# A graph network's summing pass on a ring of PSUM banks, and half of a filtered pass's one-hot columns made by ScalarE

### What is the reference?

```python
def _L1_gnn_ref(x, i, j, rbf, Wf1, bf1, Wf2, bf2, Wl, bl, gamma, beta):
    Wxh = x @ Wl.T + bl
    f_ij = silu(rbf @ Wf1.T + bf1) @ Wf2.T + bf2
    agg = segment_sum(f_ij * Wxh[j], i, num_segments=12500)
    ...
def _L2_gnn_ref(x, edge_index, W1, b1, W2, b2):
    agg = segment_sum(x[src], dst, num_segments=12500)
    h = relu((x + agg) @ W1 + b1)
    return h @ W2 + b2

x = layernorm(x + L0(x, L0_gnn_W, edge_weight, src, dst))
x = layernorm(x + L1(x, src, dst, edge_attr_64, ...))     # filtered pass
x = layernorm(x + L2(x, stack([src, dst]), ...))          # summing pass
x = layernorm(x + L3(x, stack([src, dst]), ...))          # read pass, not filtered
```

### Which lines change?

In the summing pass a piece is now two cells, that is one PSUM bank; gathers run six pieces ahead round seven banks, the eighth holds the sums, and ScalarE copies the banks of a round in three operations of 3, 2 and 2 banks. The messages lie in a ring of seven too, the counters count pieces, and `hot` is made two groups ahead. In the filtered pass VectorE makes the lower half of `hot`, and ScalarE the upper half: the absolute value of (row - 128 - partition), then relu(1 - that). The eight PSUM banks are one tensor now.

```diff
@@ sum_pass
+        RING = 7
+        LEAD_PIECES = RING - 1
+        PIECES = HALF
+        COPIES = ((0, 3), (3, 5), (5, 7))
-                msg = [sbe(f"msg{b}", [P, CG, PARTS, D], BF16) for b in range(2)]
-                got = psb[0:BANKS]
+                msg = sbe("msg", [P, RING, 2, PARTS, D], BF16)
+                total = psb[RING][:, 0:2 * VW]
+                def first_of(p):
+                    return [c // CG for c in (2 * p, 2 * p + 1) if c % CG == 0]
+                def pieces_to(g):
+                    return (g * CG + CG - 1) // 2 + 1
@@ vector
                         def first(w, g):
-                            wait(dve, x_got, w, (g - 1) * BANKS, GW * BANKS)
+                            wait(dve, x_got, w, pieces_to(g - 2), PIECES)
                         def second(w, g):
-                            wait(dve, x_sum, w, g - 1, GW)
+                            wait(dve, x_sum, w, pieces_to(g - 2), PIECES)
                         def body(w, start, last):
                             for g in range(GW):
                                 if g == 0 and not start:
                                     summed(w - 1)
+                                if g + 2 < GW:
+                                    first(w, g + 2)
+                                elif not last:
+                                    first(w + 1, g + 2 - GW)
+                                if g + 1 < GW:
+                                    second(w, g + 1)
+                                elif not last:
+                                    second(w + 1, 0)
@@ tensor
+                        def gather(w, p):
+                            for g in first_of(p):
+                                wait(pe, x_hot, w, g + 1, GW)
                                 settle(pe)
+                            for k in range(2):
+                                c = 2 * p + k
+                                i = pe.matmul(psb[p % RING][:, k * VW:(k + 1) * VW], hot[c // CG % 2][:, c % CG, :],
+                                              tab3[:, c, :, :].rearrange("p k d -> p (k d)"), start=True, stop=True)
+                            i.then_inc(x_got.sem, 1)
+                        def scatter(w, p):
+                            if p % RING in (lo for lo, hi in COPIES):
+                                hi = [hi for lo, hi in COPIES if lo == p % RING][0]
+                                wait(pe, x_msg, w, p - p % RING + hi, PIECES)
+                                settle(pe)
+                            for g in first_of(p):
+                                wait(pe, x_sel, w, g + 1, GW)
+                                settle(pe)
+                            if p == 0:
                                 wait(pe, x_acc, w, 0, 1)
...
+                        def body(w, last):
+                            for p in range(PIECES):
+                                if p + LEAD_PIECES < PIECES:
+                                    gather(w, p + LEAD_PIECES)
                                 elif not last:
+                                    gather(w + 1, p + LEAD_PIECES - PIECES)
+                                scatter(w, p)
@@ scalar
+                        def copy(w, r, lo, hi):
+                            wait(act, x_got, w, r * RING + hi, PIECES)
+                            wait(act, x_sum, w, (r - 1) * RING + hi, PIECES)
+                            settle(act)
+                            act.activation(msg[:, lo:hi, :, :, :].rearrange("p b k q d -> p b (k q d)"),
+                                           psum[:, lo * 512:hi * 512].rearrange("p (b e) -> p b e", e=512)[:, :, 0:2 * VW],
+                                           ACT.Copy).then_inc(x_msg.sem, hi - lo)
@@ read_pass, vector
                         def first(t, i, j):
-                            for m in range(2):
+                            for m in range(1 if filtered else 2):
@@ read_pass, tensor
                             if filtered:
+                                reach(pe, x_high, t, j + 1)
                                 reach(pe, x_whole, t, j - 1)
@@ read_pass, scalar
+                        def high(t, i, j):
+                            h, at = place(j)
+                            run_landed(act, x_row[h], i + j // RUN)
+                            reach(act, x_got, t, j + 1 - AHEAD_HOT)
+                            reach(act, x_high, t, j)
+                            settle(act)
+                            act.activation(away[:, :], row[h][:, at, :], ACT.Abs, bias=upper_index[:, 0:1]).then_inc(x_away.sem, 1)
+                            reach(act, x_away, t, j + 1)
+                            settle(act)
+                            act.activation(hot[BUFFER[j % RUN]][:, 1, :, :].rearrange("p c e -> p (c e)"), away[:, :], ACT.Relu,
+                                           bias=ones[:, 0:1], scale=-1.0).then_inc(x_high.sem, 1)
+                        def high_run(t, i, last=False):
+                            for j in range(AHEAD_HOT, RUN if last else RUN + AHEAD_HOT):
+                                high(t, i, j)
```

More of the change, by code:

```diff
@@ L66, in sb @@
             return ctx.enter_context(nc.sbuf_tensor(name, shape, dt))
-        def ps(name):
-            return ctx.enter_context(nc.psum_tensor(name, [P, 512], F32))
         def counter(name):
@@ L96, in build @@
         iotab = sb("iotab", [P, WIN], BF16)
+        upper_index = sb("upper_index", [P, 1])
         iotas = sb("iotas", [P, NS], BF16)
@@ L124, in build @@
         dinv = sb("dinv", [P, NT])
-        psb = [ps(f"ps_{n}") for n in range(8)]
+        psum = ctx.enter_context(nc.psum_tensor("ps", [P, 8 * 512], F32))
+        psb = [psum[:, n * 512:(n + 1) * 512] for n in range(8)]
         settled = ctx.enter_context(nc.semaphore("settled"))
@@ L168, in _ @@
             def _(act):
-                act.wait_ge(s_const.sem, 11)
+                act.wait_ge(s_const.sem, 12)
                 for w in range(LEAD):
@@ L190, in _ @@
                           allow_small_or_imprecise_dtypes=True).then_inc(s_const.sem, 1)
-                pool.wait_ge(s_const.sem, 11)
+                pool.iota(upper_index[:, :], pattern=[[0, 1]], base=-(P + 1), channel_multiplier=-1,
+                          allow_small_or_imprecise_dtypes=True).then_inc(s_const.sem, 1)
+                pool.wait_ge(s_const.sem, 12)
                 pool.memset(strides[0:1, :], float(NT)).then_inc(s_const.sem, 1)
@@ L197, in _ @@
                                    base=0, pattern=[[1, P]], channel_multiplier=-1).then_inc(s_const.sem, 1)
-                pool.wait_ge(s_const.sem, 14)
+                pool.wait_ge(s_const.sem, 15)
                 pool.tensor_scalar(negb[:, :], ident[:, :], -1.0, None, ALU.mult).then_inc(s_const.sem, 1)
                 pool.tensor_scalar(trib[:, :], ident[:, :], 1023.0, None, ALU.mult).then_inc(s_const.sem, 1)
-                pool.wait_ge(s_const.sem, 16)
+                pool.wait_ge(s_const.sem, 17)
                 pool.tensor_tensor(trib[:, :], trib[:, :], upper[:, :], ALU.add).then_inc(s_const.sem, 1)
                 pool.memset(acc[:, :, :], 0.0).then_inc(s_const.sem, 1)
-                pool.wait_ge(s_const.sem, 18)
+                pool.wait_ge(s_const.sem, 19)
             @block.vector
@@ L1177, in index_pairs @@
             sp.dma_start(to[:, :, :], half_of_pairs(w, h)).then_inc(x_pair[h].sem, 16)
+        VW = PARTS * D
         x_whole, x_rest = (counter(f"x_{x}_done") for x in ("whole", "rest"))
@@ L1201, in sum_pass @@
                 sel = [sbe(f"sel{b}", [P, CG, WIN], BF16) for b in range(2)]
-                msg = [sbe(f"msg{b}", [P, CG, PARTS, D], BF16) for b in range(2)]
-                got = psb[0:BANKS]
-                sums = [psb[4][:, m * PARTS * D:(m + 1) * PARTS * D] for m in range(2)]
+                msg = sbe("msg", [P, RING, 2, PARTS, D], BF16)
[4 more added lines that the diff above has]
+                    return (g * CG + CG - 1) // 2 + 1
                 with nc.Block() as block:
@@ L1218, in _ @@
                                     settle(sp)
-                                    wait(sp, x_msg, w, (h + 1) * GH * BANKS, GW * BANKS)
-                                    settle(sp)
                                     load(w + 1, h)
@@ L1241, in summed @@
                         def summed(w):
-                            wait(dve, x_sum, w, GW, GW)
+                            wait(dve, x_sum, w, PIECES, PIECES)
                             settle(dve)
                             dve.tensor_reduce(acc[:, bass.ds(w * 2, 2), 0:D],
-                                              psb[4][:, 0:2 * PARTS * D].rearrange("p (m k d) -> p m d k", m=2, k=PARTS),
+                                              total.rearrange("p (m k d) -> p m d k", m=2, k=PARTS),
                                               AX.X, ALU.add).then_inc(x_acc.sem, 1)
@@ L1249, in body @@
                             for g in range(GW):
-                                nw, ng = (w, g + 1) if g + 1 < GW else (w + 1, 0)
```

(62 more changed lines are left out.)

### What did one profiled run look like?

One profiled execution on the slowest core, in us unless ns is written; L12 is line 12 of the kernel. 1 busy time (PEld: TensorE's weight loads), 2 busy tenths in 40 slices (PEclk: granted clock), 3 DMA queues, 4 the chain that ended last, 5 costly groups with the idle time before them and its releaser, 6 DMA issues. The chain is left out here.

```text
span 9676.3 us, 322793 instructions
## 1 busy us (share of the span) xinstructions
PE 8013.9 (83%) x101781; PEld 6681.8 (69%) x101781; DVE 7209.6 (75%) x15205; ACT 4079.2 (42%) x13577; POOL 3271.6 (34%) x3158
## 2 busy tenths in 40 slices
PE   5788888888888888875777777773899999799997
PEld 3566666666666666664666766663777777699997
DVE  3566766676666766666999999999677777677777
ACT  2344444444444444443000000001677776588886
POOL 5777777777777777750000000001000000000000
PEclk8899999999999999997999999997999999899998
DMA  3555555555555555542655656562233332266664
GB/s 145 165 168 168 170 175 172 164 163 181 171 168 166 172 175 173 162 134 78 158 154 155 157 156 157 156 155 70 108 115 110 113 115 101 59 130 128 128 130 100
DMA packets 888700, 1385.11 MB, mean 143 GB/s; under 512 B 385366, under 2 KB 736790, under 8 KB 875878
## 3 DMA queue, kind: packets, MB, share of 16 engines
q1 hardware_dynamic: 759174, 1100.25, 41.9%
q10 hardware_dynamic: 29376, 174.02, 5.0%
q0 software_dynamic: 100000, 109.00, 3.9%
HBM read 1086.88 MB, written 295.92 MB: 143 GB/s over the span
## 5 line engine op out<-in xcount | busy, mean ns | idle before, releaser
L786 POOL DMA_INDIRECT edge_rows<-f_rows,f_index x3125 | 3226.8, 1033 | 967.3 <-issue 890.9
L559 DVE TENSOR_TENSOR x_sel<-iotab,x_pairs 128x896 bf16<-128x896 bf16 (+1 forms) x2058 | 1598.5, 777 | 369.5 <-PE ps L1292 345.2
L1062 ACT ACTIVATE f_msg<-ps,f_yew 128x64 f32<-128x64 f32 x4802 | 1053.3, 324 | 1484.6 <-PE ps L975 1373.5
L1547 PE MATMUL ps<-x_msg,x_sel 128*128 128x193 bf16 (+1 forms) x9604 | 1060.2, 250 | 478.9 <-issue 473.7
L1438 DVE TENSOR_SCALAR x_hot<-x_row,iota 128x896 bf16<-128x896 bf16 x2744 | 1114.7, 449 | 306.8 <-PE ps L1537 294.5
L1189 ACT ACTIVATE x_msg<-ps 128x384 bf16<-128x384 f32 (+1 forms) x2744 | 1014.8, 457 | 426.4 <-PE ps L1278 426.4
L1547 PEld LDWEIGHTS ps<-x_msg,x_sel 128*128 128x128 bf16 x9604 | 809.6, 98 | 541.7 <-issue 537.3
L1527 PE MATMUL ps<-tab,x_hot 128*128 (+1 forms) x28812 | 1109.1, 194 | 31.2 <-issue 25.9
L1527 PEld LDWEIGHTS ps<-tab,x_hot 128*128 128x128 bf16 x28812 | 1051.9, 99 | 82.5 <-issue 53.7
L1591 ACT ACTIVATE x_msg<-ps 128x384 bf16<-128x384 f32 (+1 forms) x2744 | 1016.5, 458 | 192.9 <-PE ps L1537 191.1
L990 PE MATMUL ps<-f_msg,f_ysel 128*128 128x192 bf16 x9604 | 1002.2, 257 | 107.0 <-issue 106.9
(11 more groups left out here) (169 smaller groups left out, 11591.4 us busy)
## 6 DMA issues: line engine op xcount, KB each, us to landing
x_row<-edge_row_dst SPq DMA_DIRECT2D x588, 448.0 KB, 4.9
edge_rows<-zeros ACTq DMA_DIRECT2D x204, 833.0 KB
f_piece<-edge_rows SPq DMA_DIRECT2D x343, 476.0 KB
f_yrow<-edge_row_src SPq DMA_DIRECT2D x686, 224.0 KB
x_row<-edge_row_src SPq DMA_DIRECT2D x98, 1568.0 KB, 6.3
x_f<-edge_rows SPq DMA_DIRECT2D x294, 476.0 KB, 3.6
edge_rows<-f_rows,f_index POOLq DMA_INDIRECT x3125
x_row<-edge_row_dst SPq DMA_DIRECT2D x196, 224.0 KB, 3.4
```

The lines of the kernel that those rows point to most:

```text
L559: return dve.tensor_tensor(sel[:, :, :].rearrange("p c (e two) -> p c e two", two=2), iotab[:, 0:columns].rearrange("p (e two) -> p e two" ...
L786: pool.indirect_dma_start(out=rowbuf, out_offset=bass.IndirectOffsetOnAxis(ap=index[:, j:j + 1], axis=0), in_=rows[:, j, :], in_offset=Non ...
L1062: i = act.activation(msg[g % 2][:, c, 0, :], got[g % 2][:, c * D:(c + 1) * D], ACT.Copy, scale=yew[h][:, lo + c:lo + c + 1])
L1547: o = pe.matmul(sums[c // 2][:, c % 2 * V:(c % 2 + 1) * V], sel[b][:, c, :], upper_half(msg[b][:, c, :]) if filtered else msg[b][:, c, :], ...
```

### How fast was the old version?

| | |
|---|---|
| time, median of 3 runs | 9673.86 us (9673.35 to 9679.08) |
| the profiled execution | 9678.08 us, span 9676.3 us |
| TensorE busy, whole span | 8013.9 us (83%) |
| VectorE busy, whole span | 7209.6 us (75%) |
| ScalarE busy, whole span | 4079.2 us (42%) |
| filtered pass, first to last gather matmul | 4560.8 to 6656.4 us |
| summing pass, first to last copy | 6798.4 to 8228.8 us |
| read pass without filter, first to last copy | 8368.2 to 9608.3 us |

### Did it help?

Change in run time: -3.5%.

The changed kernel takes 9335.92 us (median of 8 runs, 9322.6 to 9339.96) against 9673.6 us before (8 runs, 9668.93 to 9679.08). The ratio is 0.9649, with a 95% interval from 0.9638 to 0.9659: 338 us less.

The account below looks back on a forecast made before the run. VectorE was taken to bound the filtered pass and TensorE, waiting for copies, the summing pass. Net gains of about 200 us (247 less 45) and 190 us from 9673.6 us gave 9,285 us, between 9,215 and 9,385.

Parts of the forecast that it names:

- the two mechanisms: Filtered pass: one-hot operation moved off VectorE, net about 200 us; summing pass: TensorE freed from waiting for copies, 190 us.
- VectorE bounds it, and one operation of 0.36 us less in each of 686 steps is worth 247 us: Filtered pass: VectorE runs without a gap, so moving one of two one-hot operations takes 0.36 us from each step, 247 us.
- ScalarE's pair of operations stays off the path: Filtered pass: ScalarE's two operations with waits take at most 2.5 us, likely 2.0 us, on an otherwise nearly idle engine.
- the forecast's strongest way to a slower kernel: Filtered pass: ScalarE's pair serial with gathers, 686 steps some 2,330 us against 2,096, total 9,730 us; chance of slower 0.04.
- TensorE's slack of 0.66 us: Filtered pass: most of the time between gather end and VectorE's use of it goes; 45 us taken off the gain.
- the hitch at the end of each run of seven: Filtered pass: a delay at each of 98 run ends, said to show more as TensorE's slack shrinks; 45 us taken off.
- TensorE waits in small pieces for the copies; a lead and fewer, longer copies free it, 190 us: Summing pass: with gathers six pieces ahead and fewer, longer copies TensorE alone binds; 13.6 ns on 14,455 matmuls, 190 us counted.
- the pace of the other read pass: Summing pass: matmuls at 98.6 ns each should reach the 85 ns of the other reading pass, whose matmuls have the same width.

### Why was the prediction near, and where its steps missed?

The forecast was 9,285 us, between 9,215 and 9,385 us, with a chance of 0.94 that the kernel gets faster; 9,336 us was measured. The direction and both stages were named; the gain is 338 us where about 390 us were forecast, and one of the two mechanisms was not the one named.

**The main cause** of the gain is in two passes that do not touch one another. With the summing ring alone, that pass went from 1432 to 1247 us. With half of the filtered pass's one-hot columns moved to ScalarE alone, that pass went from 2097 to 1915 us. The first freed TensorE, in the main of waits in its own queue, the second took an operation off the VectorE queue that bounded the pass.

**Filtered pass: VectorE bounds it, and one operation of 0.36 us less in each of 686 steps is worth 247 us.** Right as a mechanism: where nothing else holds the step, it went from about 2.88 to 2.52 us.

**ScalarE's pair of operations stays off the path, at most 2.5 us, about 2.0 us as a likely value.** Right: the profile has

```profile
L1637 ACT ACTIVATE x_hot<-x_away,ones 128x896 bf16<-128x896 bf16 x686 | 715.4, 1043 | 81.4
L1634 ACT ACTIVATE x_away<-x_row,upper_index 128x896 bf16<-128x896 bf16 x686 | 715.3, 1043 | 369.7 <-PE ps L1561 345.3 <-ACT x_hot L1637 17.0 <-DMA x_row<-edge_row_dst 7.3
```

so 1.04 us each and 2.2 us a pair from start to end (5602.30 to 5604.52), and TensorE waited for it once, for 6.4 us. That it turns out serial with the gathers was the forecast's strongest way to a slower kernel; it was not so: this pair ran beside the gather of 5603.01 and was done 1.2 us before the next one at 5605.75, which reads it. The Trainium skill, in ScalarE: Activation LUTs, What ACT_TABLE_LOAD costs, puts an operation with a bias read per partition at about 280 ns + 0.833 ns a column; worked out for 896 columns that is 1,026 ns, an estimate, and the 1,043 ns measured agree within 2%. The same page, under Table sets, says that relu and abs are in every set; the trace agrees, since the two operations start 1.17 us apart (5602.30 and 5603.47) and the first takes 1.04 us, which leaves 0.13 us between them.

**TensorE's slack of 0.66 us, from the end of a gather to the VectorE operation that reads it, shrinks and costs 45 us.** This term was mis-sized: 69 us of the 247 us were given back. The slack was read from a run of seven that is written out with constant table addresses, where a gather takes 1.39 us. Six runs of seven stand in loops, where register additions at the head of each gather made it 1.56 to 1.60 us before and about 1.70 us after. So VectorE waits about 0.2 us in every second step, beside the hitch at the end of each run of seven. The pass gained 178 us, not 200 us. With constant addresses in the loops (and so other table rows than the true ones) and nothing else changed, the gathers took 1.39 us and the pass fell from 1919 to 1823 us; that shows the cause, addresses computed in registers. Why the gather is about 0.12 us longer after the change than before was not isolated. One candidate was not tried: the changed kernel waits ahead of each gather for ScalarE's half as well, and its trace has one more semaphore operation of 51 ns there in each step (180 in the 500 us from 5000 us on).

**Summing pass: TensorE waits in small pieces for the copies; a lead and fewer, longer copies free it, 190 us.** The size held (180 us), and that TensorE alone binds afterwards held too (82 ns a matmul, 0.49 us a piece). The cause named was wrong. That the size held all the same is in part luck: it was read off the pace of the other read pass (85 ns a matmul), which does not depend on the cause, and the new order of the gathers happens to take out the waits that did cost the time. The copies had ended before the gather that waits for them, and the loads of the gather still came 119 ns apart, those of the scatter 80 ns. In the kernel before, with only two of the gather's four waits taken out and each wait left asking for a later copy, the pass fell from 1432 to 1316 us. With the ring kept and two met waits added to each piece it rose from 1252 to 1325 us. And with copies of one bank in place of two or three it stayed at 1247 us. So a wait costs TensorE's queue time even when it is long met, and the 0.16 us of two matmuls between waits do not cover it; the ring has six matmuls (0.49 us) to a piece, and about one wait to a piece. Each of these waits goes with a register sum (an addition of 32 ns) and a semaphore operation (51 ns) on that queue; which of them costs the time was not separated. Of the ring's 180 us, 116 us can be had by taking out waits alone; what the other 64 us come from (the last two waits of a gather, more lead, one-hot columns two groups ahead) was not split further. The three copies of a round took 2.79 us in place of about 2.6 us, still less than the 3.46 us of TensorE, so ScalarE kept up.

**The sum.** The time came out 51 us above the forecast. Of these the filtered pass accounts for 22 us and the summing pass for about 10 us. The other stages were 8 us longer in the profile after, most of it in the last read pass, and the profiled runs (9678.08 and 9327.49 us) stand 13 us further apart than the medians.

### What carries over to other kernels?

A wait with its register sum and its semaphore operation, or an operand address that is a register sum, was work of TensorE's queue here and cost time though no data was late. Put enough matmuls between two of them, and look for weight loads that come further apart than elsewhere (119 ns against 80 ns here) while the data they wait for is long there. Before slack is read from a stretch of the timeline, see whether that stretch is loop code or code written out once, and take the slack from the kind that runs most. When an engine that bounds a pass is relieved, the next limit can be the chain whose slack was just spent; price it by the usual step in the loop, not by the best.

### What did the runs show of the hardware that was not expected?

- In the loops, with six register additions of 32 ns at its head, a gather of 42 matmuls took 1.56 to 1.72 us in most steps; with constant addresses it took 1.39 us.
- Weight loads of a gather with a wait (an addition of 32 ns and a semaphore operation of 51 ns) ahead of each bank of two matmuls came up to 119 ns apart on average, with a wait ahead of four matmuls 0.54 / 7 = 77 ns; two waits that were already met, added to each piece of six matmuls, cost 73 us / 2401 = 30 ns a piece.
- TensorE's gathers of 42 matmuls took 1.39 us with ScalarE idle and with ScalarE reading and writing SBUF beside them.
